# Writing empty tiles of a sorted token buffer from 16 partitions instead of 128, and reading the first row numbers earlier

## The chip, the cores and the metric

The kernel runs on one core of a Trainium2 chip. What counts is the device time of one execution in microseconds (us); lower is better. The numbers below are of three timed runs and of one profiled execution, whose rows are quoted.

## The reference

The input is 128 graphs of 128 nodes with 128 features (16,384 tokens). Four layers follow, each added to its own input: a graph attention, a mixture of experts, a second graph attention, a second mixture of experts. Cut to what matters here:

```python
x = x + gat0(layernorm(x), adj)     # softmax over neighbours, elu
x = x + moe0(layernorm(x))          # 8 experts, each token goes to its best 2, gelu, weights by softmax
x = x + gat1(layernorm(x), adj)     # relu
x = x + moe1(layernorm(x))          # 32 experts, each token goes to its best 1, relu
```

## The kernel before

The work has four stages, one after the other, on all engines: `graph_layer(0)`, a first mixture, `graph_layer(1)`, a second mixture. A graph layer goes through 32 groups of four graphs. While it runs, it finds for every token its expert (in layer 1) or its pair of experts (in layer 0, 28 pairs), and a place in a buffer `xs` in HBM that is sorted by it. GpSimd scatters the rows there, 128 rows of 132 numbers at a time (`scatter`, an indirect DMA, L494, 128 of them in each layer). A row holds the 128 features, two weights, the inverse deviation (`RS`) and the token's number (`ID`).

A mixture then walks through `xs` in tiles of 128 rows, each of one expert or pair: 155 tiles in the first, 160 (40 groups of four) in the second. Two neighbouring experts share a region, one growing up from its start and one down from its end, and each expert's last tile is only partly filled. For that reason one tile of empty rows is written for each expert, from the place where its rows end (`fills`, L308 for SyncE, SP, and L1042 for ScalarE, ACT). An empty row has zeros and the token number `NOWHERE`, which the bounds check of the later scatters drops. The source is the SBUF tile `pad`, 128 partitions of one row (L158), which GpSimd sets up at L455 and L460. Layer 0 has 28 such tiles (16 on SP, 12 on ACT), layer 1 has 32 (16 and 16), and one more for each layer is written early, at L346, for tiles that nobody has.

Which rows a tile starts at isn't known when the program is built. VectorE (DVE) works it out at the end of a graph layer (`tile_table`): first the rows at which experts end (semaphore `fill_row`), then the table of tiles `tab`, for which PE turns `tabf` (L1220) and DVE writes `tab` (L847, semaphore `table`). The function `column` reads eight numbers of the table into registers of one engine (a TENSOR_LOAD, shown with L278), `numbers` is the same for any row.

On SP the order around a hand-over is written out by hand. In layer 0: `fills(0, 0)`; then `scattered(0)`, which waits for all of GpSimd's scatters (ten semaphores, one for each of the `NS` buffers) and for all fills; then the waits for `wpd` (the weights of the pairs, copied to HBM long before) and `table`; then the loop over tiles, which at every eighth tile reads row numbers (`row`) and weight rows (`wrow`) and for each tile issues a load of `xi` (L369) and one of `wt` (L371). In layer 1 the same with `xq` (L387) and `row` alone. The first mixture starts on DVE with `xn` from `xi` (L916), then PE turns it (L1231). The second starts with `xnq` from `xq` (L958). On ACT, `fills` stands between the graph layer and the mixture; in layer 1 the copies of weights `vq` (L1069) follow it.

Each engine runs its instructions in order. An engine that waits holds up everything behind it, but not the other engines.

Of the kernel before, what the change touches and what calls it, by code (L numbers as in the profile page):

```python
# [7 lines left out]
I32 = mybir.dt.int32  # L8
# [5 lines left out]
P = 128  # L14
# [16 lines left out]
NB = (E0 * (E0 - 1) // 2, E1)  # L31
NTILE = (NTOK // P + NB[0] - 1, NTOK // P + NB[1])
QUADS = NTILE[1] // 4
DUMMY = (NB[0] // 2 * REGION, NB[1] // 2 * REGION)
ROW = 132
WLO, WHI, RS, ID = 128, 129, 130, 131

RA = ROW
NOWHERE = 1 << 20
# [7 lines left out]
OF_TILE = [(j, t - a) for j, (a, k) in enumerate(TWOS) for t in range(a, a + k)]  # L47

NX, NS, ND = 7, 10, 4

APART = 6

# [29 lines left out]
def program(nc, x, adj, W_0, a_0, gamma, beta, Wr, br, W1_0, b1_0, W2_0, b2_0,  # L82
            W_1, a_1, rw, rb, W1_1, b1_1, W2_1, b2_1, out):
    with ExitStack() as ctx:
        def sb(name, shape, dt=F32):
            return ctx.enter_context(nc.sbuf_tensor(name, shape, dt))
# [3 lines left out]
        def sem(name):  # L90
            if name not in sems:
                sems[name] = ctx.enter_context(nc.semaphore(name))
            return sems[name]

        def after(eng, name, n, per=1, k=None):

            if n >= 0:
                eng.wait_ge(sem(name), per * n + (per if k is None else k))
# [7 lines left out]
        xs = (xs0, xs1)  # L106
        x2d = nc.dram_tensor("x2d", [NTOK, XW], F32, kind="Internal").ap()
        wpd = nc.dram_tensor("wpd", [NB[0] * P, PW], F32, kind="Internal").ap()
# [46 lines left out]
        first = [sb(f"first{l}", [P, NB[l] // 2, 2]) for l in range(2)]  # L155
        sgn = sb("sgn", [P, E1 // 2, 2])
        shift = sb("shift", [P, E1 // 2, 2])
        pad = sb("pad", [P, ROW])  # L158


        xb = [sb(f"xb{s}", [P, G, XW]) for s in range(NX)]
# [114 lines left out]
        def numbers(engine, ap, top):  # L276

            return nc.values_load_multi_w_load_instructions(  # L278
                ap, engines=[engine], min_val=0, max_val=top,
                skip_runtime_bounds_check_because="the table is made from counts of rows")[1]  # L280

        def column(engine, l, k, t, top):

            n = min(8, NTILE[l] - t)
            return numbers(engine, tab[l][2 * k + t // P:2 * k + t // P + 1, t % P:t % P + n], top)

        def rows_out(t):

            j = OF_TILE[t][0]
            return sem(f"x2_out{j % 4}"), 16 * sum(TWOS[a][1] for a in range(j % 4, j + 1, 4))  # L290

        def g4(t):
            return t[:, :].rearrange("p (g f) -> p g f", g=G)

# [3 lines left out]
        @block.sync  # L298
        def _(sp):
            def const(name, dst_, src):  # L300
                sp.dma_start(dst_, src).then_inc(sem(name), 16)

            def load(n):
                l, g = divmod(n, NG)
                after(sp, "x1", n - NX)
                sp.dma_start(xb[n % NX][:, :, 0:(P, XW)[l]], xg[l][g]).then_inc(sem(f"x_in{n % NX}"), 16)

            def fills(l, half):  # L308
                sp.wait_ge(sem("fill_row"), l + 1)
                for r in numbers(mybir.EngineType.SP, filli[l][0:1, 16 * half:min(16 * half + 16, NB[l])], DUMMY[l] - P):  # L310
                    sp.dma_start(xs[l][bass.ds(r, P), :], pad[:, :]).then_inc(sem(f"filled{l}"), 16)  # L311

            def scattered(l):

                for s in range(NS):
                    uses = sum(1 for n in range((l + 1) * NG) if n % NS == s)
                    sp.wait_ge(sem(f"scattered{s}"), 16 * G * uses)
                sp.wait_ge(sem(f"filled{l}"), 16 * (NB[l] + 1))

            load(0)  # L320
            const("graph_in", wraw[0][:, 0:P], W_0)
            const("graph_in", wraw[1][:, 0:P], W_1)
            for l, a in enumerate((a_0, a_1)):
                const("graph_in", arow[:, l, :, :], a.rearrange("(o k f) u -> o k (f u)", o=1, k=2).broadcast_to([P, 2, P]))
            const("adj_in", adj_i[:, :], adj)
            load(1)
            const("route_in", gcol[:, :], gamma.rearrange("(p u) -> p u", u=1))
            const("route_in", bcol[:, :], beta.rearrange("(p u) -> p u", u=1))
            const("route_in", wr_sb[:, :], Wr)
            const("route_in", brrow[:, :], br.rearrange("(u e) -> u e", u=1).broadcast_to([P, E0]))  # L330
            const("route_in", rw_row[:, :], rw)
            const("route_in", cl[1][:, :], rb.rearrange("(u e) -> u e", u=1).broadcast_to([P, E1]))
            const("w1_in", w1raw[:, :].rearrange("p (e h) -> p e h", e=E0), W1_0.rearrange("e d h -> d e h"))
            const("w1_in", b1row[:, :], b1_0.rearrange("e (c p) -> (e c) p", c=2))
            for n in range(2, NX):
                load(n)
            const("w2_in", w2s[:, :].rearrange("p (e c d) -> p (e c) d", e=E0, c=2), W2_0.rearrange("e (c p) d -> p (e c) d", c=2))
            const("b2_in", b2raw[:, :], b2_0.rearrange("(u e) d -> u (e d)", u=1).broadcast_to([96, E0 * P]))
            const("v_in", v1raw[:, :].rearrange("p (e h) -> p e h", e=E1), W1_1.rearrange("e d h -> d e h"))
            sp.wait_ge(sem("vt_zero"), 1)  # L340
            const("v2_in", vt[0:H1, :, H1 + 1:VW], W2_1.rearrange("e h d -> h e d"))
            const("v2_in", vt[H1:H1 + 1, :, H1 + 1:VW], b2_1.rearrange("(u e) d -> u e d", u=1))
            sp.dma_start(vt[0:H1, :, H1], b1_1.rearrange("e h -> h e"), allow_slow_non_contiguous=True).then_inc(sem("v2_in"), 16)
            sp.wait_ge(sem("pad"), 2)
            for l in range(2):
                sp.dma_start(xs[l][DUMMY[l]:DUMMY[l] + P, :], pad[:, :]).then_inc(sem(f"filled{l}"), 16)  # L346
            pairs = [(a, b) for a in range(E0) for b in range(a + 1, E0)]
            for n in range(NX, NG):
                load(n)
                if n == NX + 1:  # L350
                    sp.wait_ge(sem("w1c"), 1)
                    sp.wait_ge(sem("spare"), 4)
                for k in range(max(2 * (n - NX - 1), 0), min(2 * (n - NX - 1) + 2, len(pairs))):
                    for h in range(2):
                        sp.dma_start(wpd[k * P:(k + 1) * P, h * EW:(h + 1) * EW],
                                     w1c[:, pairs[k][h], :]).then_inc(sem("wpd"), 16)


            fills(0, 0)
            scattered(0)  # L360
            sp.wait_ge(sem("wpd"), 16 * 2 * len(pairs))
            sp.wait_ge(sem("table"), 1)
            for t in range(NTILE[0]):
                if t >= NXI:
                    sp.wait_ge(*rows_out(t - NXI))
                if t % 8 == 0:
                    row = column(mybir.EngineType.SP, 0, 0, t, DUMMY[0])
                    wrow = column(mybir.EngineType.SP, 0, 1, t, (NB[0] - 1) * P)
                sp.dma_start(xi[t % NXI][:, :], xs0[bass.ds(row[t % 8], P), :]).then_inc(sem(f"xi_in{t % NXI}"), 16)  # L369
                after(sp, "gelu", t - NW)  # L370
                sp.dma_start(wt[t % NW][:, :], wpd[bass.ds(wrow[t % 8], P), :]).then_inc(sem(f"wt_in{t % NW}"), 16)  # L371
            for t in range(NTILE[0] - 7, NTILE[0], 2):
                sp.wait_ge(*rows_out(t))


            for n in range(NG, 2 * NG):
                load(n)
            fills(1, 0)
            scattered(1)
            sp.wait_ge(sem("table"), 2)  # L380
            for t in range(NTILE[1]):
                j, q = divmod(t, 4)
                if q == 0 and j >= NXQ:
                    sp.wait_ge(sem(f"stored{(j - NXQ) % NOQ}"), 16 * G * ((j - NXQ) // NOQ + 1))
                if t % 8 == 0:
                    row = column(mybir.EngineType.SP, 1, 0, t, DUMMY[1])
                sp.dma_start(xq[j % NXQ][:, q, :], xs1[bass.ds(row[t % 8], P), :]).then_inc(sem(f"xq_in{j % NXQ}"), 16)  # L387
            for s in range(NOQ):
                uses = sum(1 for j in range(QUADS) if j % NOQ == s)
                sp.wait_ge(sem(f"stored{s}"), 16 * G * uses)  # L390
# [3 lines left out]
        def _(pool):  # L394
# [62 lines left out]
            pool.affine_select(out=below[:, :], in_=onesb[:, :], compare_op=ALU.is_gt, fill=0.0, base=0,  # L457
                               pattern=[[1, P]], channel_multiplier=-1)
            pool.wait_ge(sem("pad"), 1)
            pool.memset(pad[:, ID:ID + 1].bitcast(I32), NOWHERE).then_inc(sem("pad"), 1)  # L460

            pool.memset(vt[:, :, :], 0.0).then_inc(sem("vt_zero"), 1)
            bias_steps = [0]
# [506 lines left out]
        def _(act):  # L970
# [71 lines left out]
            def fills(l):  # L1042
                act.wait_ge(sem("fill_row"), l + 1)
                for r in numbers(mybir.EngineType.Activation, filli[l][0:1, 16:NB[l]], DUMMY[l] - P):
                    act.dma_start(xs[l][bass.ds(r, P), :], pad[:, :]).then_inc(sem(f"filled{l}"), 16)

            graph_layer(0)
            fills(0)
            for t in range(NTILE[0]):
                after(act, "l1", t)  # L1050
                after(act, "l2", t - 2)
                for j in range(4):
                    c = (j // 2) * EW + H0 + j % 2
# [7 lines left out]
            for i in range(-1, QUADS + 1):  # L1061
# [15 lines left out]
                if j >= 0:  # L1077
                    after(act, "hq_ps", j)
                    after(act, "yq", j - 2)
                    for q in range(4):  # L1080
                        c = slice(q * P, (q + 1) * P)
# [223 lines left out]
```

## Time and profile before

| | |
|---|---|
| median of three runs | 1227.9 us |
| lowest and highest | 1226.59 and 1229.17 us |
| the profiled execution's own time | 1227.38 us |
| its span, first to last instruction | 1225.5 us |
| busy: PE, DVE, ACT, POOL | 970.9, 731.0, 724.1, 787.3 us |
| graph layer 0, up to the end of its scatters | 0 to 327 us |
| first mixture | 336 to 684 us |
| graph layer 1 | 685 to 949 us |
| second mixture | 958 to 1225 us |

All times within the profile are counted from the first instruction. Engines are named PE (matmul; PEld its weight loads), DVE, ACT, POOL (GpSimd) and SP. A name with a q (SPq, ACTq) is the engine's sequencer: what it issues or reads, such as DMAs and register loads, doesn't count as busy time. In the chain of waits each piece is what the end of the kernel hung on at that time; "DMA a<-b" there is the time from a DMA's issue until its last byte is down and the waiting engine goes on. "issue" is time for which the profile names no reason.

### The profile page before, as it was taken

Reading aid. Unit: us, or ns where it says so; the run is one execution under the profiler, and the core shown is the slowest. Engines: PE = TensorE matmul, PEld = TensorE weight load, DVE = VectorE, ACT = ScalarE, POOL = GpSimd, SP = SyncE. Lnnn points to the kernel's source line nnn. Section 1 sums busy time; section 2 is a strip of 40 time slices with the busy share of each in tenths; the row PEclk is TensorE's granted clock in tenths of the full one; section 3 lists DMA queues with packets and bytes.
Section 4 is the critical chain, followed back from the end, with each engine's and each line's share of the span. In section 5 each row is a group of like instructions: output and inputs, shape, how many; then the busy total and the mean of one; then the engine's idle time right before and its main releaser. Section 6 shows DMA issues by size and latency. Waiting matters only on the chain.

```text
span 1225.5 us, 27153 instructions
## 1 busy us (share of the span) xinstructions
PE 970.9 (79%) x7099; PEld 862.6 (70%) x7099; DVE 731.0 (60%) x3189; ACT 724.1 (59%) x2414; POOL 787.3 (64%) x996
## 2 busy tenths in 40 slices
PE   5888888886089999999999499999981366876672
PEld 4667777776089999999999378888871354655451
DVE  7798898887356666666666168888883122222120
ACT  3988888984045555555555399999960343444340
POOL 4568777777537666676677217787877166666665
PEclk9989988896589999999999799999995666556655
DMA  8133431211376777777674212232212432322210
GB/s 198 36 111 121 136 106 56 69 45 37 97 198 184 186 188 183 184 189 183 179 187 118 62 27 80 74 86 75 77 42 87 115 82 83 83 80 83 78 56 8
DMA packets 146325, 130.73 MB, mean 107 GB/s; under 512 B 26434, under 2 KB 117420, under 8 KB 146176
## 3 DMA queue, kind: packets, MB, share of 16 engines
q1 hardware_dynamic: 123872, 92.89, 30.0%
q0 software_dynamic: 18272, 34.21, 8.3%
q10 hardware_dynamic: 4032, 1.89, 0.5%
q8 instruction: 63, 1.03, 0.4%
q14 instruction: 86, 0.70, 0.2%
HBM read 83.15 MB, written 49.61 MB: 108 GB/s over the span
## 4 chain that ended last, share of the span: by engine, by line
PE 52%; issue 18%; DVE 9%; another core or an unknown queue 9%; ACT 5%; SPq 2%; DMA 1%; POOL 1%; POOLq 0%; DVEq 0%; ACTq 0%
PE bank L1254 12%; PE bank L1239 11%; PE bank L1131 6%; PE bank L1148 4%; PE bank L1270 3%; PE bank L1160 3%; PE bank L1161 3%; PE bank L1172 2%; PE bank L1280 2%; SPq L311 2%; PE bank L1197 2%; DVE xnq L958 2%; PE bank L1251 1%; PE bank L1231 1%
## 5 line engine op out<-in xcount | busy, mean ns | idle before, releaser
L494 POOL DMA_INDIRECT xs<-staged,dst x256 | 257.3, 1005 | 77.6 <-issue 68.8
L1054 ACT ACTIVATE hT<-bank,wt 128x128 f32<-128x128 f32 x620 | 176.7, 368 | 165.3 <-PE bank L1254 89.1
L530 POOL DMA_INDIRECT out<-oq,xq x160 | 162.6, 1016 | 108.8 <-DVE oq L965 61.4
L523 POOL DMA_INDIRECT x2d<-ob,xi x155 | 157.1, 1014 | 87.3 <-POOL ob L520 61.0
L1254 PE MATMUL bank<-w2s,hT 128*128 x1240 | 189.7, 289 | 0.0
L1254 PEld LDWEIGHTS bank<-w2s,hT 128*128 128x128 f32 x1240 | 163.3, 192 | 3.9 <-issue 0.2
L1239 PE MATMUL bank<-xnT,wt 128*128 128x128 f32 x1240 | 165.3, 277 | 0.3 <-ACT hT L1054 0.3
L1239 PEld LDWEIGHTS bank<-xnT,wt 128*128 128x128 f32 x1240 | 151.9, 193 | 0.7 <-issue 0.5
L965 DVE SCALAR_TENSOR_TENSOR oq<-bank,xq 128x512 f32<-128x512 f32 x40 | 27.6, 691 | 192.4 <-remote 109.4
L1003 ACT ACTIVATE p<-bank,nm 128x128 f32<-128x128 f32 x256 | 102.5, 401 | 19.7 <-DVE nm L707 15.2
L927 DVE COPY xnT<-bank 128x128 f32<-128x128 f32 x155 | 45.1, 291 | 112.1 <-PE bank L1231 69.9
L1075 ACT ACTIVATE xnqT<-bank 128x512 f32<-128x512 f32 x40 | 23.9, 597 | 144.2 <-remote 54.0
L1004 ACT ACTIVATE p<-bank,nm 128x128 f32<-128x128 f32 x256 | 104.1, 407 | 0.0
L1017 ACT ACTIVATE rl<-bank,rinv 128x128 f32<-128x128 f32 x256 | 96.2, 449 | 3.0 <-DVE staged L699 1.8
L1280 PE MATMUL bank<-xnqT,vq 128*32 128x128 f32 x320 | 67.7, 383 | 38.2 <-issue 36.6
L1172 PEld LDWEIGHTS bank<-hg,pt 128*128 128x128 f32 x512 | 68.6, 196 | 29.3 <-issue 29.3
L679 DVE SCALAR_TENSOR_TENSOR pm<-p 128x128 f32<-128x128 f32 x256 | 61.5, 286 | 42.1 <-ACT p L1004 35.5
L1148 PE MATMUL bank<-wcat,xT 128*128 128x128 f32 x512 | 79.3, 305 | 7.3 <-DVE wa L614 3.7
L1280 PEld LDWEIGHTS bank<-xnqT,vq 128*32 128x32 f32 x320 | 45.2, 153 | 52.7 <-issue 45.1
L1131 PE MATMUL bank<-ident,xnq 128*128 128x128 f32 x160 | 40.5, 401 | 51.9 <-DVE xnq L958 50.3
L1160 PEld LDWEIGHTS bank<-wa,xT 128*128 128x128 f32 x512 | 75.1, 211 | 5.7 <-issue 2.0
L1148 PEld LDWEIGHTS bank<-wcat,xT 128*128 128x128 f32 x512 | 72.4, 218 | 9.4 <-ACT xT L992 4.9
(213 smaller groups left out, 2353.0 us busy)
## 6 DMA issues: line engine op xcount, KB each, us to landing
wt<-wpd SPq DMA_DIRECT2D x155, 258.0 KB
xq<-xs SPq DMA_DIRECT2D x160, 66.0 KB
xi<-xs SPq DMA_DIRECT2D x155, 66.0 KB
xb<-x2d SPq DMA_DIRECT2D x32, 258.0 KB
xb<-in_x SPq DMA_DIRECT2D x32, 256.0 KB
wpd<-w1c SPq DMA_DIRECT2D x56, 129.0 KB
xs<-staged,dst POOLq DMA_INDIRECT x256
out<-oq,xq POOLq DMA_INDIRECT x160
```

What stands on the lines that cost most here:

```text
L494: pool.indirect_dma_start(out=xs[l], out_offset=bass.IndirectOffsetOnAxis(ap=dst[b % ND][:, c:c + 1], axis=0), in_=stag[s][:, q, 0:ROW], i ...
L523: pool.indirect_dma_start(out=x2d, out_offset=bass.IndirectOffsetOnAxis(ap=xi[t % NXI][:, ID:ID + 1].bitcast(U32), axis=0), in_=ob[:, t % ...
L530: pool.indirect_dma_start(out=orow, out_offset=bass.IndirectOffsetOnAxis(ap=xq[j % NXQ][:, q, ID:ID + 1].bitcast(U32), axis=0), in_=oq[j % ...
L1003: act.activation(p1[:, q, :], S[:, q, :], ACT.Exp, bias=nm[:, q:q + 1])
L1004: last = act.activation(p2[:, q, :], S[:, q, :], ACT.Exp, bias=nm[:, q:q + 1], scale=SLOPE[l])
L1054: last = act.activation(hT[t % 2][:, j, :], HID[t % 2][:, j, :], ACT.Gelu, bias=wt[t % NW][:, c:c + 1])
L1131: last = pe.transpose(to[:, q * P:(q + 1) * P], src[:, q, 0:P], ident[:, :])
L1148: last = pe.matmul(HB[:, c], xT[:, c], wcat[l][:, :], start=(q == 0), stop=(q == G - 1), skip_group_check=True)
L1160: pe.matmul(S[:, c], xT[:, c], wa1[l][:, :], start=False, stop=False, skip_group_check=True)
L1239: last = pe.matmul(HID[t % 2][:, j, :], wt[t % NW][:, c:c + P], xnT[t % 2][:, :], start=(j == 0), stop=(j == 3), skip_group_check=True)
L1254: last = pe.matmul(to, hT[t % 2][:, 2 * h + c, :], w2s[:, bass.ds(e + c * P, P)], start=False, stop=(h == 1 and c == 1), skip_group_check= ...
L1280: last = pe.matmul(HQ[j % 2][0:H1, q * P:(q + 1) * P], vq[j % NVQ][:, q, 0:H1], xnqT[:, q * P:(q + 1) * P], start=(q == 0), stop=(q == 3), ...
```

## The change

Three things are changed.

1. `pad` becomes 16 partitions' worth of eight rows: each partition holds 8 x 132 numbers, all set up as empty rows. A fill reads partitions 0 to 15 and writes the same 128 rows of `xs`; every partition gives one contiguous piece of eight rows (4224 bytes), where before each of 128 partitions gave one row (528 bytes). This holds for the fills of SP, those of ACT and the two early ones. Bytes and number of the fills stay.
2. GpSimd's `memset` of `pad` covers 1056 columns instead of 132, and the one that writes `NOWHERE` covers eight.
3. On SP the first row numbers of a mixture are read before the wait for scatters and fills: first the wait for `table`, then the TENSOR_LOADs (two in layer 0, one in layer 1), then the waits for `wpd` and for `scattered(l)`, then the loop, which no longer reads at tile 0.

```diff
--- before.py
+++ after.py
@@ -47,6 +47,8 @@
 OF_TILE = [(j, t - a) for j, (a, k) in enumerate(TWOS) for t in range(a, a + k)]
 
 NX, NS, ND = 7, 10, 4
+
+PADS = 16
 
 APART = 6
 
@@ -155,7 +157,8 @@
         first = [sb(f"first{l}", [P, NB[l] // 2, 2]) for l in range(2)]
         sgn = sb("sgn", [P, E1 // 2, 2])
         shift = sb("shift", [P, E1 // 2, 2])
-        pad = sb("pad", [P, ROW])
+
+        pad = sb("pad", [P, P // PADS * ROW])
 
 
         xb = [sb(f"xb{s}", [P, G, XW]) for s in range(NX)]
@@ -289,6 +292,9 @@
             j = OF_TILE[t][0]
             return sem(f"x2_out{j % 4}"), 16 * sum(TWOS[a][1] for a in range(j % 4, j + 1, 4))
 
+        def empty_tile(rows):
+            return rows.rearrange("(p k) c -> p (k c)", p=PADS)
+
         def g4(t):
             return t[:, :].rearrange("p (g f) -> p g f", g=G)
 
@@ -308,7 +314,7 @@
             def fills(l, half):
                 sp.wait_ge(sem("fill_row"), l + 1)
                 for r in numbers(mybir.EngineType.SP, filli[l][0:1, 16 * half:min(16 * half + 16, NB[l])], DUMMY[l] - P):
-                    sp.dma_start(xs[l][bass.ds(r, P), :], pad[:, :]).then_inc(sem(f"filled{l}"), 16)
+                    sp.dma_start(empty_tile(xs[l][bass.ds(r, P), :]), pad[0:PADS, :]).then_inc(sem(f"filled{l}"), 16)
 
             def scattered(l):
 
@@ -343,7 +349,7 @@
             sp.dma_start(vt[0:H1, :, H1], b1_1.rearrange("e h -> h e"), allow_slow_non_contiguous=True).then_inc(sem("v2_in"), 16)
             sp.wait_ge(sem("pad"), 2)
             for l in range(2):
-                sp.dma_start(xs[l][DUMMY[l]:DUMMY[l] + P, :], pad[:, :]).then_inc(sem(f"filled{l}"), 16)
+                sp.dma_start(empty_tile(xs[l][DUMMY[l]:DUMMY[l] + P, :]), pad[0:PADS, :]).then_inc(sem(f"filled{l}"), 16)
             pairs = [(a, b) for a in range(E0) for b in range(a + 1, E0)]
             for n in range(NX, NG):
                 load(n)
@@ -357,13 +363,15 @@
 
 
             fills(0, 0)
+            sp.wait_ge(sem("table"), 1)
+            row = column(mybir.EngineType.SP, 0, 0, 0, DUMMY[0])
+            wrow = column(mybir.EngineType.SP, 0, 1, 0, (NB[0] - 1) * P)
+            sp.wait_ge(sem("wpd"), 16 * 2 * len(pairs))
             scattered(0)
-            sp.wait_ge(sem("wpd"), 16 * 2 * len(pairs))
-            sp.wait_ge(sem("table"), 1)
             for t in range(NTILE[0]):
                 if t >= NXI:
                     sp.wait_ge(*rows_out(t - NXI))
-                if t % 8 == 0:
+                if t % 8 == 0 and t > 0:
                     row = column(mybir.EngineType.SP, 0, 0, t, DUMMY[0])
                     wrow = column(mybir.EngineType.SP, 0, 1, t, (NB[0] - 1) * P)
                 sp.dma_start(xi[t % NXI][:, :], xs0[bass.ds(row[t % 8], P), :]).then_inc(sem(f"xi_in{t % NXI}"), 16)
@@ -376,13 +384,14 @@
             for n in range(NG, 2 * NG):
                 load(n)
             fills(1, 0)
+            sp.wait_ge(sem("table"), 2)
+            row = column(mybir.EngineType.SP, 1, 0, 0, DUMMY[1])
             scattered(1)
-            sp.wait_ge(sem("table"), 2)
             for t in range(NTILE[1]):
                 j, q = divmod(t, 4)
                 if q == 0 and j >= NXQ:
                     sp.wait_ge(sem(f"stored{(j - NXQ) % NOQ}"), 16 * G * ((j - NXQ) // NOQ + 1))
-                if t % 8 == 0:
+                if t % 8 == 0 and t > 0:
                     row = column(mybir.EngineType.SP, 1, 0, t, DUMMY[1])
                 sp.dma_start(xq[j % NXQ][:, q, :], xs1[bass.ds(row[t % 8], P), :]).then_inc(sem(f"xq_in{j % NXQ}"), 16)
             for s in range(NOQ):
@@ -457,7 +466,7 @@
             pool.affine_select(out=below[:, :], in_=onesb[:, :], compare_op=ALU.is_gt, fill=0.0, base=0,
                                pattern=[[1, P]], channel_multiplier=-1)
             pool.wait_ge(sem("pad"), 1)
-            pool.memset(pad[:, ID:ID + 1].bitcast(I32), NOWHERE).then_inc(sem("pad"), 1)
+            pool.memset(pad[:, :].rearrange("p (k c) -> p k c", c=ROW)[:, :, ID].bitcast(I32), NOWHERE).then_inc(sem("pad"), 1)
 
             pool.memset(vt[:, :, :], 0.0).then_inc(sem("vt_zero"), 1)
             bias_steps = [0]
@@ -1042,7 +1051,7 @@
             def fills(l):
                 act.wait_ge(sem("fill_row"), l + 1)
                 for r in numbers(mybir.EngineType.Activation, filli[l][0:1, 16:NB[l]], DUMMY[l] - P):
-                    act.dma_start(xs[l][bass.ds(r, P), :], pad[:, :]).then_inc(sem(f"filled{l}"), 16)
+                    act.dma_start(empty_tile(xs[l][bass.ds(r, P), :]), pad[0:PADS, :]).then_inc(sem(f"filled{l}"), 16)
 
             graph_layer(0)
             fills(0)
```

## Rows read from the trace of the kernel before

**Rows 1.** The page's 40 equal slices of the span: PE, and its granted clock
```profile
PE   5888888886089999999999499999981366876672
...
PEclk9989988896589999999999799999995666556655
```

**Rows 2.** Chain of waits, 300 to 345: start us, length us, what
```profile
313.25 1.22 SPq L278
...
321.15 0.70 SPq L311
...
329.68 0.33 SPq L311
...
333.28 1.66 DMA xs<-pad
...
335.14 0.53 SPq L278
...
336.40 0.37 SPq L369
```

**Rows 3.** Timeline, 308 to 343: start, length, engine, line, tiles, idle before
```profile
314.42 15.62 ACTq L1045 DMA_DIRECT2D xs<-pad  x12
314.67 18.95 SPq L311 DMA_DIRECT2D xs<-pad  x16
...
321.91 0.21 DVE L838 TENSOR_SCALAR tabf<-ta 128x2 f32<-128x2 f32 x1 [1.24 <-DVE ta L837]
...
326.25 0.96 POOL L494 DMA_INDIRECT xs<-staged,dst  x1 [0.30 <-issue]
...
327.28 0.28 DVE L847 CAST tab<-bank 8x128 int32<-8x128 f32 x1 [0.98 <-issue]
...
338.67 0.45 PE L1231 MATMUL bank<-ident,xn 128*128 128x128 f32 x1 [11.43 <-DVE xn L916]
```

**Rows 4.** Chain of waits, 925 to 967
```profile
951.77 0.33 SPq L311
...
954.86 2.44 DMA xs<-pad
...
957.75 0.53 SPq L278
...
958.49 0.35 SPq L387
```

**Rows 5.** Timeline, 928 to 966
```profile
935.86 19.33 SPq L311 DMA_DIRECT2D xs<-pad  x16
935.89 18.08 ACTq L1045 DMA_DIRECT2D xs<-pad  x16
...
941.07 0.28 DVE L847 CAST tab<-bank 4x128 int32<-4x128 f32 x1 [0.47 <-issue]
...
948.30 0.96 POOL L494 DMA_INDIRECT xs<-staged,dst  x1 [0.30 <-issue]
954.90 1.92 ACT L1069 ACTIVATE vq<-vt 128x161 f32 x8 [33.50 <-issue]
```

**Rows 6.** Busy time of PE, PEld, DVE, ACT, POOL; clock, DMA share, GB/s
```profile
320.00:326.00 6.00, 0.00 (x0) 0.00 (x0) 1.03 (x7) 0.00 (x0) 4.72 (x5) 0.50 0.41 124
954.00:955.00 1.00, 0.00 (x0) 0.00 (x0) 0.00 (x0) 0.10 (x1) 0.00 (x0) 0.50 0.93 271
```

**Rows 7.** Chain of waits, 655 to 692: the last scatter to x2d
```profile
683.01 2.17 DMA x2d<-ob,xi
```

**Rows 8.** One stretch of the first mixture, one group of the second, 1000 to 1100
```profile
350.00:400.00 50.00, 50.00 (x446) 49.11 (x446) 31.98 (x141) 26.44 (x93) 32.67 (x46) 1.00 0.70 183
...
L530 POOL DMA_INDIRECT out<-oq,xq x64 | 65.3, 1020 | 36.3 <-DVE oq L965 19.8 <-issue 16.5
```

**Rows 9.** Timeline of POOL, 0 to 50
```profile
8.94 4.38 POOL L462 MEMSET vt<- 128x5152 f32 x1
16.52 0.20 POOL L425 TENSOR_TENSOR ve<-var,eps 128x4 f32<-128x4 f32 x1 [3.20 <-DVE var L589]
```

## The prediction

> **What bounds the kernel now.** I read the 40 slices first. PE stands at 9 tenths through the first expert mixture, but its row has two hollows that the change can touch, the 11th slice with 0 and the 31st and 32nd with 1 and 3, and its granted clock is down there too [rows 1]. (The 4 of the 23rd is the way back from the mixture to the graphs, which isn't touched.) They are the two hand-overs: the graph layer has scattered its rows to `xs`, and the mixture must load them back. So the second view is the chain of waits through each hollow, and the third the timeline of the same stretch, which tells what the other engines had ready.
>
> First hand-over. SP loads the rows of the empty tiles into registers at 313.25 (1.22 us) and issues 16 fills. Its last fill is issued at 333.28 and lands 1.66 later, at 334.94. Only then come two loads from the tile table (0.53 each), and the first `xi` load is issued at 336.40 [rows 2]. What else did it need? The table was written at 327.28 + 0.28 = 327.56, and POOL's last scatter began at 326.25 [rows 3]. A scatter of the same kind, the last `x2d` one, has landed 2.17 after its beginning [rows 7], so the last `xs` scatter is down at about 328.4. PE waits all the while: its first transpose has 11.43 us of idle time ahead of it, released by DVE `xn`, which waits for `xi` [rows 3]. The fills, then, are late by 334.9 - 328.4 = 6.5 us, and the table loads add another 1.1 behind them.
>
> Second hand-over, the same picture: last fill issued at 954.86, landed 2.44 later at 957.30, one table load of 0.53, first `xq` load at 958.49 [rows 4]. The last scatter began at 948.30, so it is down at 950.5, and the table was ready at 941.35 [rows 5].
>
> Why do 16 fills of SP take 19 us [rows 3, 5]? By their pace in the chain. While POOL scatters, an issue of a fill takes 0.70 on SP, and from 329.68 in the first and 951.77 in the second stretch, when the scatters are down, 0.33 [rows 2, 4]. The last eight fills begin at 329.68 to 333.28, seven steps of 0.51; the eight before them took 329.68 - 314.67 = 15.0, or 1.9 each [rows 2, 3]. It is not bandwidth: the 16 DMA engines are busy 0.41 in 320 to 326 at 124 GB/s, against 0.93 at 271 GB/s in 954 to 955, where two queues issue 128-row fills with no scatter beside them [rows 6]. DVE, which issues no DMA, stalls in the same stretch (1.24 us ahead of L838 behind an own instruction [rows 3]). Something that scatters and fills share beside the engines' time is jammed.
>
> **The change part by part.**
> (1) Fills of 16 partitions by eight rows. Bytes stay (67.6 KB each), and so does the count of fills (28, then 32); the pieces of each fall from 128 of 528 bytes to 16 of 4224. No row shows a fill of 16 pieces beside scatters, so I bound it. Lower end: the jam is one of pieces and goes, each fill costs what it costs now without scatters, 0.52. SP is then through at 314.67 + 16 x 0.52 = 323.0 and 935.86 + 8.3 = 944.2, ACT sooner, and even with 2.44 to land the fills are down before the last scatter. Upper end: the jam is one of DMAs or bytes and the pace stays. I take the lower end: without scatters fills of 128 pieces run from two queues at once at 271/67.6 = 4.0 a us, with scatters all DMAs together make 124/67.6 = 1.8 [rows 6], so neither their count nor their bytes alone is the limit, and the piece count is the one thing that the change cuts eightfold.
> What is late next? In layer 0 the table path: ready at 327.56, then the same 1.42 that now lies between landing and first `xi` issue (334.98 to 336.40), so 328.98, and the ten waits for scatters, now behind the loads, some 0.3: 329.3. The gain is 336.40 - 329.3 = 7.1. If the jam that POOL's scatters leave lasts as long as now (to 329.68), it is 330.1 and 6.3. In layer 1 the last scatter: 950.5 + 0.3 for the waits + 0.1 for the registers of the first issue = 950.9, gain 958.49 - 950.9 = 7.6; with the jam to 951.77, 952.1 and 6.4. Sum 12.7 to 14.7; I take 13.7.
> (2) Table loads ahead of the last wait. They are off the path if the fills are late (1.1 in layer 0, 0.5 in layer 1), and already inside (1) if they are not: in layer 0 they hang on the table, which is then the last to be ready together with the scatters, and in layer 1 they end at about 945. SP's table load moves past nothing but the waits for scatters, fills and `wpd`. Behind the table wait, which now comes first, SP has only these waits and the loads queued, no DMA. Cost none; without cover 1.1.
> (3) ACT's fills end sooner too, so its Gelu table and the `vq` copies, now begun at 954.90, after ACT's own fills of 18.08 [rows 5], are not late next: ACT's fills would be issued by 935.9 + 8.3 = 944.2, and eight copies take 1.92.
> (4) The larger `pad`. POOL's memset grows from 132 to 1056 columns; by the `vt` memset of 5152 columns in 4.38 us, 0.85 ns a column, it costs 0.9 us instead of 0.2. POOL then idles 3.20 before its next work at 16.52 [rows 9], so this is hidden; bare it would be 0.7.
> Do the two shifts reach the end? After the first hand-over PE is busy 50.00 of 50.00 us at clock 1.00 from 350 to 400, and after the second POOL's 64 output scatters of a stretch of 100 us take 65.3, with 16.5 between them and 19.8 of waits for DVE `oq` [rows 8], which in turn waits for earlier scatters to be down: a ring with a period of its own. Both stages begin with the first tile loaded and nothing in them hangs on an absolute time, so they move as a whole. The span and what lies around it are 1227.4 in the profiled execution, 0.5 below the median of the three runs. 1227.4 - 13.7 = 1213.7; as a median some 1214.
>
> **The rivals.**
> Rival 1, the jam is one of DMAs or bytes: the fills keep their pace while the scatters run. What is saved is the table loads behind the last landing, 1.1 + 0.5 = 1.6, and for the eight fills a hand-over that SP issues afterwards between nothing (0.52 each as now) and 0.33 each (only the register steps of 0.19 left), 2 x 8 x 0.33 = 5.3 at most. 1227.4 less 1.6 to 6.9: 1220.5 to 1225.8, say 1223. For it: DVE stalls too, though its own instructions have no pieces [rows 3]; that speaks for semaphores or the like, of which a DMA keeps as many. Against it: 4.0 DMAs per us pass unhindered once the scatters are down.
> Rival 2, which ends slower: 16 partitions are too narrow a source. Sixteen pieces of 4224 bytes read from 16 partitions, an eighth of those that feed a fill now. If they can be read only at a quarter of the full rate, then by 271/0.93 = 291 GB/s [rows 6] that is 73 GB/s and 0.93 us a fill: 28 fills end at 314.7 + 26.0 = 340.7 and land at 342.4, 7.4 later than now, less 1.1 for the loads; 32 fills end at 935.9 + 29.8 = 965.7, landed 968.1, 10.8 later, less 0.5. 1227.4 + 16.6 = 1244. It turns slower from about 0.66 us a fill on (0.70 in layer 0, 0.61 in layer 1). Against it: nothing in the trace reads a large transfer from few partitions, so it is neither shown nor excluded; the present fills run at 0.26 us in all when two queues issue, far from that.
> The Trainium skill has the rule behind this rival (SBUF — State Buffer, Door 1: The DMA port swizzle): a transfer's rate depends on how many of 16 ports its partitions reach, and partitions 0 to 15 reach four of them. With the 435 GB/s that the page gives for 16 ports this is an estimate of 109 GB/s and 0.62 us a fill, which by the same sums would be 1225, a gain of some 2 us. No run shows it yet.
> Rival 3, the shift is lost on the way: the second mixture runs in pulses of POOL's order, and a start at another phase could cost one gap. It would cost up to one of the two gains, 7, and give 1220.
>
> **How the numbers follow.** Forecast 0.60 (1211 to 1217), rival 1 0.22, rival 2 0.09, rival 3 0.09. The range reaches from 1209.5 to 1226.5: it holds the forecast's case with its own spread, rivals 1 and 3, and leaves rival 2's 0.09 and some of the edges out. Under 0.2%, 2.5 us, a measurement of this kernel can't tell from no change. Faster: the forecast, rival 3 and most of rival 1, 0.80. Same: the rest of rival 1 and the skill's port sum, 0.10. Slower: rival 2 and a little for a stage that restarts badly, 0.10.
>
> **What the changed profile would show.** Step 1 right: SP's issues take 0.33 or less all through, its last fill is issued before 325 and 946, and the chain at both hand-overs runs through a POOL scatter's landing or the table, not `pad`; first `xi` at 329 to 330, first `xq` at 951 to 952. Rival 1: still 0.70 steps, last fills near 333 and 954. Rival 2: long landings, DMA engines busy near 1 at under 110 GB/s. Step 2: no table load between the last landing and the first issue. Rival 3: both first loads 7 us earlier and the end less than 12. I am wrong above all if a fill's price is neither in its pieces nor its issue but in the reading of `pad`.

## The result, and the profile after

The changed kernel takes 1233.46 us in the median of 14 runs (1230.61 to 1237.38), the kernel before 1227.94 on the same chip (14 runs): ratio 1.0044, 95% interval 1.003 to 1.0057. It is slower by some 5.5 us, where I had forecast 14 us less. The profiled execution took 1235.4 us. I take the length of a hand-over from SP's first fill to its first load of the mixture. Before it was 336.40 - 314.67 = 21.7 and 958.49 - 935.86 = 22.6 us [rows 2 to 5]. The rows that answer to rows 2 are these, the chain of waits of the changed kernel through the first hand-over (start us, length us, what):

```profile
312.74 1.20 SPq L281
...
320.65 0.70 SPq L317
...
329.20 0.32 SPq L317
...
330.75 0.89 SPq L317
...
333.41 0.50 SPq L317
...
333.96 1.85 SPq L281
...
335.84 0.52 SPq L281
...
336.92 0.40 SPq L377
```

L317 is the fill, L281 the load of row numbers, L377 the first `xi` load. While POOL scatters, an issue still takes 0.70. From 329.20 on it takes 0.32, with 0.89 now and then. The last fill is issued at 333.41, 19.3 us after the first, where it was 18.6 before; the forecast had it out before 325. The table loads that were to be hidden take 1.85 and 0.52 before the first `xi` load at 336.92. The timeline of the same stretch, to set beside rows 3:

```profile
313.92 15.67 ACTq L1054 DMA_DIRECT2D xs<-pad  x12
314.14 19.77 SPq L317 DMA_DIRECT2D xs<-pad  x16
...
321.41 0.22 DVE L847 TENSOR_SCALAR tabf<-ta 128x2 f32<-128x2 f32 x1 [1.24 <-DVE ta L846]
...
325.76 0.96 POOL L503 DMA_INDIRECT xs<-staged,dst  x1 [0.31 <-issue]
...
327.15 0.28 DVE L856 CAST tab<-bank 8x128 int32<-8x128 f32 x1 [0.47 <-issue]
...
339.26 0.45 PE L1240 MATMUL bank<-ident,xn 128*128 128x128 f32 x1 [12.15 <-DVE xn L925]
```

This hand-over is now 336.92 - 314.14 = 22.8 us, 1.1 longer. Scatters (325.76) and table (327.15) are within 0.5 us of where they were, DVE has its 1.24 us stall again, and PE idles 12.15 instead of 11.43. The second hand-over, chain and timeline:

```profile
953.98 0.32 SPq L317
...
955.75 1.20 SPq L317
...
957.13 1.15 SPq L317
...
958.46 1.16 SPq L317
...
959.80 3.23 DMA xs<-pad
...
963.57 0.37 SPq L396
```

```profile
938.01 22.60 SPq L317 DMA_DIRECT2D xs<-pad  x16
938.04 18.92 ACTq L1054 DMA_DIRECT2D xs<-pad  x16
...
950.47 0.96 POOL L503 DMA_INDIRECT xs<-staged,dst  x1 [0.30 <-issue]
```

Here, where two queues issue, each of SP's last issues comes to take 1.15 to 1.20 and follows after about 1.34, so the last fill is issued 21.8 us after the first instead of 19.0, and needs 3.23 to land instead of 2.44, with the table load now hidden behind it: 963.57 - 938.01 = 25.6 us, 2.9 longer. Both hand-overs together went from 44.4 to 48.3. What the DMA engines did meanwhile stands in the stretches that answer to rows 6 (busy time of PE, PEld, DVE, ACT, POOL; clock, DMA share, GB/s):

```profile
320.00:326.00 6.00, 0.00 (x0) 0.00 (x0) 0.88 (x6) 0.00 (x0) 4.47 (x6) 0.50 0.97 142
957.00:961.00 4.00, 0.00 (x0) 0.00 (x0) 0.00 (x0) 0.61 (x3) 0.00 (x0) 0.50 0.96 100
```

Their share rose from 0.41 to 0.97 in the first for about the same bytes (124 and 142 GB/s). After the scatters, with fills alone, they are 0.96 busy and move 100 GB/s, where before 0.93 went with 271. ACT's queue carries nothing but its 28 fills, so its line of the page gives a price per piece (packets, MB, share of 16 engines), first before, then after:

```profile
q10 hardware_dynamic: 4032, 1.89, 0.5%
```

```profile
q10 hardware_dynamic: 896, 1.89, 1.4%
```

0.5% of 16 x 1225.5 us is 98 us, over 28 fills and 16 engines 0.22 us for an engine's part of a fill, eight pieces. 1.4% of 16 x 1233.6 is 276 us, or 0.62 us for the same part in one piece: 67.6 KB / 0.62 us = 109 GB/s. The shares are rounded to a tenth of a per cent, but the trace's records of the single packets give the same means, 0.22 and 0.62. (Beside the pieces each fill has 16 packets of 4 bytes, of some 9 ns each; 28 x 144 = 4032 and 28 x 32 = 896.)

### The profile page after: what moved, and what is told of

It is laid out like the page before. It is cut to its first block, busy times and chain, and to the rows that moved or that the text cites. A ratio compares the mean times of both kernels' runs of the same rounds, so it can differ in the third digit from the quotient of the medians.

```text
span 1233.6 us, 27152 instructions
## 1 busy us (share of the span) xinstructions
PE 992.1 (80%) x7099; PEld 878.8 (71%) x7099; DVE 729.8 (59%) x3189; ACT 725.9 (59%) x2414; POOL 787.6 (64%) x996
## 4 chain that ended last, share of the span: by engine, by line
PE 43%; issue 17%; POOL 13%; DVE 9%; another core or an unknown queue 9%; ACT 5%; SPq 3%; DMA 1%; POOLq 0%; DVEq 0%; ACTq 0%
PE bank L1263 12%; PE bank L1248 11%; POOL xs L503 8%; PE bank L1140 4%; PE bank L1279 3%; POOL staged L448 2%; PE bank L1157 2%; SPq L317 2%; PE bank L1289 2%; PE bank L1169 2%; DVE xnq L967 2%; PE bank L1260 1%; PE bank L1240 1%; PE bank L1170 1%
## 5 line engine op out<-in xcount | busy, mean ns | idle before, releaser
L936 DVE COPY xnT<-bank 128x128 f32<-128x128 f32 x155 | 45.1, 291 | 113.6 <-PE bank L1240 73.9
L1084 ACT ACTIVATE xnqT<-bank 128x512 f32<-128x512 f32 x40 | 23.9, 597 | 147.9 <-remote 65.4
L1289 PE MATMUL bank<-xnqT,vq 128*32 128x128 f32 x320 | 74.5, 412 | 36.1 <-issue 34.5
L1289 PEld LDWEIGHTS bank<-xnqT,vq 128*32 128x32 f32 x320 | 48.7, 164 | 53.6 <-issue 45.0
L1279 PE MATMUL bank<-vq,hqT 33*128 33x128 f32 x320 | 78.9, 421 | 4.5 <-ACT hqT L1091 4.5
L1279 PEld LDWEIGHTS bank<-vq,hqT 33*128 33x128 f32 x320 | 67.6, 310 | 17.4 <-issue 12.6
```

The lines of the kernel that those rows point to most:

```text
L1279: last = pe.matmul(YQ[j % 2][:, q * P:(q + 1) * P], hqT[j % 2][0:H1 + 1, q * P:(q + 1) * P], vq[j % NVQ][0:H1 + 1, q, H1 + 1:VW], start=(q ...
L1289: last = pe.matmul(HQ[j % 2][0:H1, q * P:(q + 1) * P], vq[j % NVQ][:, q, 0:H1], xnqT[:, q * P:(q + 1) * P], start=(q == 0), stop=(q == 3), ...
```

## The experiments

The kernels with an interval in the table were timed against the kernel before in alternation; the others ran once, with their profile. Chips differ (the kernel before had medians of 1227.6 to 1234.0), so only ratios and hand-overs are compared. Two names come back in the expectations: the port theory says that reading neighbouring partitions is what is slow (rival 2 of the prediction), the order theory that the loss comes from the new order of waits and table loads on SP. The table has the hand-overs, each from the first fill of SP (L317, L311) to the first `xi` and `xq` load in the timeline.

| kernel | first | second | sum | ratio to before, 95% |
|---|---|---|---|---|
| before, two executions | 21.7, 21.9 | 22.6, 23.2 | 44.4, 45.1 | 1 |
| changed, two executions | 22.8, 22.8 | 25.6, 26.4 | 48.3, 49.2 | 1.0044 (1.003 to 1.0057) |
| 16 partitions, old order | 23.9 | 27.3 | 51.2 | 1.0054 (1.0033 to 1.0076) |
| 128 partitions, new order | 20.8 | 22.7 | 43.5 | 0.9988 (0.9975 to 1.0001) |
| every eighth partition, 16 | 24.1 | 25.0 | 49.1 | 1.0036 (1.002 to 1.0051) |
| every fourth, 32 | 23.4 | 24.8 | 48.2 | 1.0032 (1.0021 to 1.0043) |
| 0 to 31 | 20.6 | 22.3 | 42.9 | 0.9993 (0.998 to 1.0006) |
| 32 to 95 | 23.7 | 25.1 | 48.8 | 1.0045 (1.0028 to 1.0063) |
| 0 to 63 | 23.9 | 23.9 | 47.9 | a single run |
| 128, new order, 14 to 14 | 20.6 | 22.5 | 43.1 | 0.9992 (0.9978 to 1.0005) |
| 0 to 31, new order, 14 to 14 | 20.0 | 21.3 | 41.3 | 0.9989 (0.9974 to 1.0003) |

**One part at a time.** The fills of 16 partitions with the old order of waits and table loads:

```diff
-            sp.wait_ge(sem("table"), 1)
-            row = column(...)      # and wrow
-            sp.wait_ge(sem("wpd"), ...)
             scattered(0)
+            sp.wait_ge(sem("wpd"), ...)
+            sp.wait_ge(sem("table"), 1)      # the same in layer 1
...
-                if t % 8 == 0 and t > 0:
+                if t % 8 == 0:
```

> The 16-partition fills without the new order on SP. Port theory (16 neighbouring partitions feed a fill at about 105 GB/s, 0.64 us each): all of the loss and none of the 1.6 us of the order, so 1235, slower than the full change by 1 to 2. Order theory (the loss comes from table loads of 1.85 us beside full DMA queues and from the moved waits): 1228, the time of the kernel before.

And the new order with `pad` of 128 partitions:

```diff
-PADS = 16 ... pad[0:PADS, :]
+pad = sb("pad", [P, ROW]) ... pad[:, :]
```

> The new order on SP with the fills of 128 partitions as before. Port theory: 1.1 us less at the first hand-over and 0.5 at the second, 1226.3. Order theory: 1233, the time of the full change. In the trace the first xi load should be issued about 1 us after the last fill has landed less, near 335.3, and SP's last fill near 333.3 as before.

The fills alone cost 1.0054 and 6.8 us of hand-overs. The hand-overs put that above the whole change; the intervals of the two ratios overlap and can't. The order alone gives 0.9988 with an interval that reaches 1.0001, so its gain shows in the hand-overs and not surely in the time. Its chain shows the step as it was meant:

```profile
328.74 0.33 SPq L317
...
332.35 1.81 DMA xs<-pad
...
334.40 0.37 SPq L377
```

The last fill lands after 1.81, the table loads lie inside, and the first `xi` load follows 0.24 later. First hand-over 1.0 shorter (1.1 expected), the second 0 to 0.5. So the order theory falls: the reordering is worth about a microsecond and the loss is the fills'. The table loads beside the last landing take 0.56 and 0.52 here. The 1.85 us of a table load in the changed kernel is a result of the full DMA queues, not their cause.

**Which partitions.** Every eighth partition, same 16 pieces of 4224 bytes:

```diff
-pad[0:PADS, :]
+pad[0:P:P // PADS, :]
```

> The full change, but pad is read from every eighth partition (0, 8, ... 120) instead of 0 to 15: same 16 pieces of 4224 bytes, other partitions. Port theory (twice as many ports, eight): a piece takes half of the 0.64 us, fills alone run at 200 GB/s and are no longer the bound for one queue; 1226 to 1228. Rival, large pieces are slow in themselves (a piece of 4224 bytes takes 0.64 us wherever it comes from): 1233.5 as the full change, 100 GB/s again.

And every fourth, 32 pieces of four rows (`PADS = 32` beside it):

> The full change with pad read from every fourth partition, 32 pieces of 2112 bytes. Port theory (all 16 ports): full rate, as with 128 partitions, 1226.3 like the order alone, and landings after the last fill of 1.7 to 2.4. Large-piece rival: half of the loss stays, 1230. Both: the pace while POOL scatters stays at 0.70 steps, since it did with 16 pieces.

ACT's queue, first of the one, then of the other:

```profile
q10 hardware_dynamic: 896, 1.89, 0.5%
```

```profile
q10 hardware_dynamic: 1344, 1.89, 0.4%
```

A piece of 4224 bytes now costs 0.5% of the span, 0.22 us instead of 0.62 (0.215 by the records of the packets). So neither the size of a piece nor reading 16 partitions is slow, but reading 16 neighbours is: large pieces are cleared. Yet both kernels are as slow as the changed one. The reason stands in their chains, one fill of each late in the first hand-over:

```profile
335.54 0.50 SPq L317
```

```profile
335.13 0.47 SPq L317
```

SP takes 0.50 and 0.48 to issue, not 0.33, and a fill follows the other after 0.68 and 0.66. That is felt twice. With the order alone the slow steps beside the scatters end in the first hand-over 3.5 us after the last scatter's beginning and eight fills follow; here they end 4.5 and 4.4 after it and nine fills follow. Nine steps of 0.68 for eight of 0.51 make 2.0 us and the longer jam 1.0, of the 3.3 by which the first hand-over of the every-eighth kernel is longer than with the order alone. The transfer was mended and the issue had become dearer, a cost that no theory of mine had.

**Neighbours, more of them.** 32 partitions from 0, four rows each:

```diff
-PADS = 16
+PADS = 32
```

> The full change with 32 neighbouring partitions (0 to 31), four rows each. It differs from the run with every fourth partition in the place of the source alone. Port theory (8 of 16 ports): a piece of 2112 bytes takes twice the 0.086 us it took there, 0.17, some 210 GB/s in all, which is faster than one queue issues, so no backlog with SP alone. Step theory (a source whose partitions lie apart costs SP 0.15 us more for each issue, 0.48 instead of 0.33): the issues are back at 0.32 and the last eight fills follow at 0.51. Both hand-overs together within 0.5 us of the new order alone, ratio to before 0.999. If neighbouring partitions were slow in themselves, it would lie with the full change at 1.004.

```profile
332.13 0.31 SPq L317
```

```profile
q10 hardware_dynamic: 1344, 1.89, 0.6%
```

Issues are at 0.31 again, and 0.6% against 0.4% for the same pieces from every fourth partition makes a part of a fill 0.26 us against 0.18 (1230.8 and 1236.3 us of span; the records of the packets give 0.27 and 0.17). I had expected up to twice the time; measured is 1.5 to 1.6 times. Sum of hand-overs 42.9, the ratio 0.9993 is not told from 1. Then 64 partitions, from 32 and from 0:

```diff
-PADS = 16 ... pad[0:PADS, :]
+PADS = 64 ... pad[32:32 + PADS, :]      # pad[0:PADS, :] in the second
```

> The full change with partitions 32 to 95, two rows each: 64 pieces of 1056 bytes, neighbours, on all 16 ports by the port theory. Pieces then take under 0.06 us, issues 0.33, landing of the last fill 1.7 to 2.2. Ratio to before 0.999 as with the new order alone; piece count theory (fewer pieces speed up the issue beside the scatters) would want the pace to be better than with 128 pieces, 0.995, which the 16 and 32 piece runs speak against.

> 64 partitions from 0, where the earlier run had 64 from 32. What makes an issue dearer (0.52 instead of 0.32)? If it is a source that doesn't start at partition 0 and go on by one, issues take 0.32 here, pieces of 1056 bytes on 8 ports 0.078 us instead of 0.047. If it is the shape of 64 pieces, issues stay at 0.52.

```profile
334.99 0.52 SPq L317
```

```profile
335.89 0.47 SPq L317
```

My step theory (a source whose partitions lie apart costs more to issue) falls: these are neighbours, and an issue takes 0.52 and 0.47. Against my expectation of 0.999 the first of them is as slow as the changed kernel. In their pieces they do differ as expected: a piece of 1056 bytes takes 0.068 us from 0 to 63 and 0.047 from 32 to 95, medians of the packets' records. For the start at 32 a part may be owed to it, for 64 pieces from 0 none can be. The price of an issue goes with the shape of the transfer: 0.31 to 0.33 with 16, 32 or 128 neighbours from 0, 0.47 to 0.52 with 64, or with partitions apart. I have no rule for it.

**What slows the issues while POOL scatters.** All fills on SP, none on ACT (new order, 128 partitions):

```diff
 act:        graph_layer(0)
-            fills(0)
 sp:         for r in numbers(...filli[l][0:1, 0:16]...) + numbers(...filli[l][0:1, 16:NB[l]]...):
```

> The new order, all fills of both layers on SP, none on ACT. What slows the issues while POOL scatters? If each queue is held back by itself, SP issues 7 or 8 fills until 3 us after the last scatter, as before, and 20 follow at 0.52: the hand-over of layer 0 grows from 20.8 to 31 us. If a limit is shared by the queues, SP takes ACT's share too and has 13 to 17 down by then, with a step of about 1 us instead of 1.9: 26 us.

```profile
314.43 23.38 SPq L317 DMA_DIRECT2D xs<-pad  x28
339.88 0.38 SPq L377 DMA_DIRECT2D xi<-xs  x1
```

25.5 us. The 26 of the shared limit seems to fit, but my 31 was added up wrongly (15 + 20 x 0.52 and the landing make 27), so the sum doesn't decide. In single issues SP had ten fills out by 328.5 here, against seven of SP and ten of ACT in the kernel before, and 18 at 0.51 follow. The second hand-over agrees: SP has its seventh fill out 11.3 us after its first, and in the kernel before (twice) and the new order alone, with ACT beside it, after 10.9, 13.3 and 12.5; the whole takes 28.6 us. So SP takes up little of what ACT leaves: each queue is held back mostly by itself. Then each fill as two DMAs of 64 rows:

```diff
-                    sp.dma_start(xs[l][bass.ds(r, P), :], pad[:, :])
+                    sp.dma_start(xs[l][bass.ds(r, P), :][0:64, :], pad[0:64, :])
+                    sp.dma_start(xs[l][bass.ds(r, P), :][64:P, :], pad[64:P, :])
```

> New order, each fill as two DMAs of 64 rows from 64 partitions: twice the DMAs, the same bytes and rows. What sets the pace beside the scatters? If one DMA, whatever it holds, passes per beat, 7 or 8 DMAs of SP (4 tiles) are out when the scatters are down, and 24 follow: first hand-over near 27 us. If it is bytes or rows, 14 to 16 DMAs are out by then and it is near 25.

```profile
314.55 0.56 SPq L317 DMA_DIRECT2D xs<-pad  x1
316.14 0.70 SPq L318 DMA_DIRECT2D xs<-pad  x1
317.84 0.75 SPq L317 DMA_DIRECT2D xs<-pad  x1
320.32 0.70 SPq L318 DMA_DIRECT2D xs<-pad  x1
323.20 0.70 SPq L317 DMA_DIRECT2D xs<-pad  x1
327.04 0.70 SPq L318 DMA_DIRECT2D xs<-pad  x1
330.18 0.70 SPq L317 DMA_DIRECT2D xs<-pad  x1
330.91 0.47 SPq L318 DMA_DIRECT2D xs<-pad  x1
```

Six DMAs of 64 rows were issued while POOL scattered, three tiles' worth, where six or seven of 128 rows were before. So what a DMA holds, bytes or rows, doesn't set the pace. That the pace counts DMAs is not shown by this, for every DMA, half or whole, comes with two register steps of SP, and these are held up as well. In the kernel before (min/median/max in ns, 300 to 345):

```profile
L311 SPq FUSED_REGOPS  x16: 3/37/711, 314.5 to 333.2; - x16
L311 SPq MOVE xs<-pad x16: 3/29/1397, 314.6 to 333.2; - x16
```

A MOVE of 29 ns takes 0.70 or 1.40 there, and some of the DMA issues beside it 0.01. SP's whole stream goes on in steps of 0.70, and from one fill to the next there are two to four of them. The hand-over is 35.0, more than the 27 expected, since the 26 DMAs that are left follow at 0.66 (an issue of 64 rows takes 0.47 here too). Last, the fills only behind the last scatter:

```diff
 def fills(l, half):
     sp.wait_ge(sem("fill_row"), l + 1)
+    for s in range(NS):
+        sp.wait_ge(sem(f"scattered{s}"), ...)      # the same on ACT
```

> New order, fills of 128 partitions, but SP and ACT begin their fills only when all scatters are down. If it is the scatters beside them that slow the issues, all steps are 0.51 and the last scatter is down at its normal time, some 2.2 after its beginning: with 16 fills in 8.2 us and the landing, the hand-overs are 3 to 5 us longer than with the new order alone (25 and 27). If the fills were slow by their own number, steps would grow to 0.7 or more here too.

```profile
329.00 2.19 DMA xs<-staged,dst
...
332.79 0.38 SPq L320
...
333.36 0.37 SPq L320
```

```profile
332.79 8.19 SPq L320 DMA_DIRECT2D xs<-pad  x16
344.50 0.37 SPq L380 DMA_DIRECT2D xi<-xs  x1
```

No 0.70 step is left: 16 fills in 8.19 us with a second queue beside them, and the last scatter is down 2.19 after it began. DVE's stalls are gone too: the table is ready 8.5 us after the row numbers of the fills, where it took 14.3 in the kernel before. The stall is an effect of fills and scatters at the same time. From the last scatter's beginning to the first `xi` load it takes 344.50 - 329.00 = 15.5 us, against 336.40 - 326.25 = 10.2 in the kernel before and 9.2 in the new order alone. That is 6.3 more than the latter, where 3 to 5 were expected, so it still pays to issue in the jam.

**Candidates.** The fills of layer 0 shared evenly between SP and ACT, with 128 partitions, and with 0 to 31:

```diff
-filli[l][0:1, 16 * half:min(16 * half + 16, NB[l])]      # SP; ACT: 16:NB[l]
+filli[l][0:1, 0:NB[l] // 2]                              # SP; ACT: NB[l] // 2:NB[l]
```

> The new order with fills of 128 partitions, and in layer 0 the 28 fills shared 14 to 14 between SP and ACT instead of 16 to 12. SP has two fills fewer after the scatters, at 0.52 each: 1.0 us off the first hand-over beyond the new order alone, ratio to before 0.998. If the pace beside the scatters were shared between the queues, ACT's two more would cost SP some of it and the gain be near 0.5.

> The candidate to beat both: new order, 32 neighbouring partitions from 0, and in layer 0 the fills shared 14 to 14. Hand-overs 19.6 to 20.1 and 22.3 by adding up the parts, 2.2 us under the 44.4 of the kernel before: ratio 0.998, at the edge of what can be told from no change.

The first missed its 1.0 us: the first hand-over is 20.6 against 20.8 with the order alone. SP is through sooner, its last fill issued 17.4 us after the first instead of 18.7, but the landing then takes 2.90 instead of 1.81. ACT had begun late: its read of 14 row numbers took 3.65 us (4.00 in the second candidate) where the read for 12 takes 1.0, so its fills start 2.2 (2.5) us behind SP's. Why that read is so long stays open. So these two runs don't settle what an even share would bring, nor whether the queues hold each other back. The second has the shortest hand-overs of all, 41.3, 3 us under the kernel before, and the ratio 0.9989 has an interval that reaches 1.0003. It beats the changed kernel clearly and the kernel before not measurably.

**Do other stages pay?** The profiled execution was 8.1 us longer in its span, 4.0 of them in the hand-overs and 3.0 in the second mixture (first `xq` load to the end, 270.0 against 267.0). Both kernels were profiled once more on one chip, and narrow fills tried in one layer each:

> The kernel before, unchanged, profiled once more on the chip of this batch, to see how much a stage varies between executions. Hand-overs 21.7 and 22.6 within 0.3, the second mixture (first xq load to the end) 267 within 1 if 267.0 was typical; up to 270 if the stage wanders by itself.

> The changed kernel once more. If only the hand-overs pay, they are 22.8 and 25.6 again and the second mixture has the length that it has in the kernel before on this chip. If the change also costs in that stage, it is longer again by about 3.

> The changed kernel with 16-partition fills in layer 0 alone, 128 partitions in layer 1. Port theory: first hand-over 22.8, second 22.7 as with the order alone. If the second mixture's 3 us come from the narrow fills of layer 1, they are gone here.

> The same the other way round. First hand-over 20.8, second 25.6; the second mixture longer by 3 if the narrow fills of layer 1 cost there too, else as in the kernel before.

```diff
-empty_tile(xs[l][...]), pad[0:PADS, :]
+(empty_tile(xs[l][...]), pad[0:PADS, :]) if l == 0 else (xs[l][...], pad[:, 0:ROW])      # l == 1 in the other
```

SP's DMAs around the second hand-over of the kernel before, profiled again, and of the kernel with narrow fills in layer 1 alone:

```profile
937.72 20.08 SPq L311 DMA_DIRECT2D xs<-pad  x16
960.90 5.07 SPq L387 DMA_DIRECT2D xq<-xs  x9
```

```profile
936.58 23.95 SPq L317 DMA_DIRECT2D xs<-pad  x16
963.24 3.02 SPq L396 DMA_DIRECT2D xq<-xs  x6
```

The kernel before now has 1232.1 - 960.9 = 271.2 us for its second mixture, beyond the 270 that I had allowed. The changed kernel, beside it, has 1237.1 - 963.4 = 273.7, again 2.5 more. But with narrow fills in one layer alone it is 271.4 (layer 0) and 271.1 (layer 1), as in the kernel before, and with no narrow fill at all, in the order alone, 274.0. The stage wanders from 266 (the kernel with partitions 0 to 63) to 274 between executions, with and without the change, so single executions can't say whether it costs anything there; a loss of a microsecond or two is not excluded. The hand-overs do follow it, layer by layer: narrow in layer 0, 22.9 and 23.1; narrow in layer 1, 20.8 and 26.7. Between the two kernels the sum of the hand-overs differs by 4.0 in the first pair of executions and by 4.1 in the second; the medians' 5.5 has an interval from 3.7 to 7.0 (0.003 and 0.0057 of 1228). So the hand-overs hold most of the loss, and may hold all of it.

## Why the prediction was wrong

The views were read rightly: the chain went through `pad`'s fills at both hand-overs, and whatever changed a hand-over changed the time. In the rows with a ratio, the sum less 44.4 and the difference by the ratio stay within 1.7 us of each other.

Step (1), where it failed. "The jam is one of pieces and goes": it isn't and doesn't. With 16, 32, 64 and 128 pieces SP goes on in steps of 0.70 beside scatters, and DMAs of half the rows pass no faster. That the piece count is the one thing that the change cuts eightfold was a property of the change and no evidence of the jam. The evidence that I took for pieces, 4.0 DMAs a us without scatters against 1.8 with them, spoke only for a joint effect of both kinds and left its measure open; rival 1, by which the fills keep their pace, read it rightly. The forecast had SP through with its fills at 323.0 at 0.52 each; it was through at 333.9, and the gain of 12.7 to 14.7, the whole forecast, didn't come.

Step (1), what was left out of it: the forecast gave the narrow source no price. Rival 2 did. Its mechanism is what happened: a fill read from partitions 0 to 15 moves at 100 to 109 GB/s and keeps all 16 DMA engines busy. Its size was wrong; it set 0.93 us a fill, and with it 1244, from a quarter of 291 GB/s, and a quarter was a guess; measured are 0.62 us and 109 GB/s, and 1233. The price of the narrow source by itself, the old order kept, is 6.8 us of hand-overs. That every eighth partition brings the same pieces back to 0.22 shows that it is the place of the partitions, not their number. The rule of the Trainium skill (SBUF — State Buffer, Door 1: The DMA port swizzle) gave an estimate of 109 GB/s and 0.62 us, and the trace agrees. I had turned it into 1225, a small gain, since I let the fills run at that rate from their start to 333.8. But the engines also carry ten scatters in that time, SP gets no fill out sooner than its steps allow, and what is issued afterwards finds full queues: issues of 1.15 to 1.20 instead of 0.33, a landing of 3.23 instead of 2.44, a table load of 1.85 instead of 0.53.

Step (2) was right. Hidden behind the landing, 1.1 and 0.5 were expected, 1.0 and 0 to 0.5 came, ratio 0.9988. In the changed kernel the step is worth at least as much, though the first table load takes 1.85 there: the narrow fills in the old order have hand-overs of 23.9 and 27.3, in the new 22.8 and 25.6 to 26.4.

Step (3) had no occasion: `vq` began at 960.39 instead of 954.90, later with ACT's fills. It was not last. Step (4), the larger `pad`, left no mark: the first fill is at 314.14, earlier than before. That the shifts reach the end held for the losses, within the noise of the time; the gains were too small to tell.

Of the forecast of what the profile would show, "still 0.70 steps, last fills near 333" (rival 1) and "long landings, DMA engines busy near 1 at under 110 GB/s" (rival 2) both came true, together; I had priced them only one at a time. Rival 3 can't be judged, since no shift of 13 us took place.

What stays open: what scatters and fills share. Shown is that it needs both at once, that it is felt by SP's register steps, by its issues and by DVE, that each queue is held back mostly by itself, and that neither the bytes nor the rows nor the pieces of a DMA set its pace. Whether it counts DMAs or the instructions of a queue is not shown; fills with fewer register steps each would tell. Open as well are the price of an issue by the source's shape and whether the second mixture loses anything.

## What to carry to other kernels

Before a transfer is reshaped for fewer and larger pieces, ask three prices apart: what the issue costs, what one piece costs at that place of SBUF, and what holds the queue now. A source of few neighbouring partitions can turn a transfer that hid behind its issue into the bound; 32 neighbours kept most of the rate here, 16 didn't. And where a queue is slow only beside another's traffic, test what the slow steps count (here not bytes, rows or pieces) before anything is built on it.

## What the runs showed that I had not expected

- The time that SP takes to issue one DMA of 67.6 KB depends on the source's shape: 0.31 to 0.33 us from 16, 32 or 128 neighbouring partitions beginning at 0, 0.47 from 64, 0.48 from every fourth, 0.50 from every eighth, 0.52 from 32 to 95, and 0.47 for half as many rows from 64 partitions.
- Beside POOL's indirect scatters the instruction streams of SP and ACT go on in steps of 0.70, register steps of 0.03 to 0.04 included, and DVE stalls as well, while POOL keeps its own step of 1.26. It ends 3.4 to 3.7 us after the last scatter's beginning where an issue costs 0.31 to 0.33, and 4.1 to 4.8 where it costs 0.47 to 0.52, halves of a fill included.
- A table load of eight numbers took 1.85 us on SP instead of 0.53 while the DMA engines were full of long pieces, and one on ACT 3.23 instead of 0.72 in the second hand-over.
